# The first self-attention's causal mask is added by VectorE inside its maximum; filling products are added in other stages

## What was changed

The mask products of the first pass are gone, so that its score products start their banks themselves. The mask tile, of one block of 128 columns before, has a block of zeros ahead of the triangle now, so that one tile serves both query tiles. VectorE runs one fused pass for each head and query tile: scores plus mask, written back to PSUM, with the row's maximum as its second output. That makes four passes a step in place of two reductions, over 128 or 256 scores each. The second pass, with the keys on the partitions, is untouched. Besides, the numbers of filling products change in the first and third layers' self-attention reading stage, at the end of the cross-attention and ahead of the first mixture of experts.

```diff
@@ -214,7 +214,7 @@
     end = lay(end, ("oxo", [P, 4, P], F32), ("ono", [P, 4 * XR, XD], F32), ("rdo", [P, 4 * XR], F32))
     assert lay(mix, ("sx", [P, 4, S2], F32)) <= main
 
-    lay(top, ("ident0", [P, P], F32), ("causal0", [P, P], F32))
+    lay(top, ("ident0", [P, P], F32), ("causal0", [P, 2 * P], F32))
     end = max(end, lay(top, ("dBraw", [4 * R0, D], F32), ("dB", [4 * R0, D], F32R)))
     assert lay(at["wl"], ("dAraw", [P, F0, R0], F32)) <= at["wd"]
     assert end <= nc.sbuf_usable_end, (end, nc.sbuf_usable_end)
@@ -630,14 +630,14 @@
                 product(k, 0, 1)
                 if k == 0:
                     low_turned(k)
-                    keep_warm(3, 2)
+                    keep_warm(3, 4)
                 delta_weights(k)
-                keep_warm(3, 4 if k else 2)
+                keep_warm(3, 5 if k else 3)
                 turn_read(k, 0, 3, 0)
-                keep_warm(3, 2)
+                keep_warm(3, 3)
                 turn_read(k, 0, 3, 1)
                 if k:
-                    keep_warm_until(3, (2, wmc_ok(k, 1)))
+                    keep_warm_until(3, (0, wmc_ok(k, 1)))
                 projected(k, 0)
                 projected(k, 1)
                 if k == 0:
@@ -666,11 +666,6 @@
 
                 qks, kT, qT = v("qks0"), v("kT0"), v("qT0")
 
-                def diagonal(bank):
-
-                    blocks = ps[:, bank, :].rearrange("p (n q) -> p n q", q=P)
-                    return blocks[:, 0:4:3, :]
-
                 def scores(i):
 
                     g, bank = i // 2, 2 - 2 * (i % 2)
@@ -678,14 +673,11 @@
                         pe.wait_ge(*kx_ok(0, PAIRS))
                     if i >= 2:
                         pe.wait_ge(*max_ok(0, i - 1))
-                    for n in range(2):
-                        pe.matmul(diagonal(bank + n), identr[:, :], v("causal")[:, 0:P].unsqueeze(1).broadcast_to([P, 2, P]),
-                                  start=True, stop=True)
                     for qt in range(QT):
                         for n in range(2):
                             r = row(2 * (i % 2) + n)
                             mm = pe.matmul(ps[:, bank + n, qt * S:qt * S + (qt + 1) * P], qT[r, g, columns(qt)],
-                                           kT[r, g, 0:(qt + 1) * P], start=False, stop=True, skip_group_check=True)
+                                           kT[r, g, 0:(qt + 1) * P], start=True, stop=True)
                     mm.then_inc(s_ok.sem, 1)
 
                 def turn_maxima(g):
@@ -1137,6 +1129,8 @@
                     u, s = j // KT, j % KT
                     if 0 < j < NJ and s % 2 == 0:
                         key_masks(j)
+                    if j == NJ + 1:
+                        keep_warm(4, 2)
                     if j >= 2:
                         values(j - 2)
                     if j >= NJ:
@@ -1250,9 +1245,9 @@
                     for c in chunks:
                         pe.matmul(ps[:, u, :], xnT[:, c, columns(TILES[k][u])], base[:, c, :], start=(c == 0), stop=False)
 
-                keep_warm_until(2, (2, x_ok([2, 4][k], 1)), (3, mv_ok(j, 1)))
+                keep_warm_until(2, (2 if k else 5, x_ok([2, 4][k], 1)), (3 if k else 4, mv_ok(j, 1)))
                 for u in units:
-                    keep_warm(2, 1)
+                    keep_warm(2, 1 if u or k else 3)
                     turn_tile(TILES[k][u], xn_ok(j, u + 1))
                 pe.wait_ge(*mix_in(k, 32))
                 for u in units:
@@ -1917,10 +1912,14 @@
                     if g >= 3 and half == 0:
                         divided(g - 3)
                     dve.wait_ge(*s_ok(0, i + 1))
+                    if i == 0:
+                        dve.wait_ge(*const_ok(0, 1))
                     for qt in range(QT):
-                        h0 = g * GH + 2 * half
-                        ins = dve.tensor_reduce(qks[:, qt, 0, h0:h0 + 2, 3 * HD:3 * HD + 1],
-                                                ps[:, 2 - 2 * half:4 - 2 * half, qt * S:qt * S + (qt + 1) * P], AX.X, ALU.max)
+                        for n in range(2):
+                            scored = ps[:, 2 - 2 * half + n, qt * S:qt * S + (qt + 1) * P]
+                            ins = dve.tensor_tensor_reduce(scored, scored, v("causal0")[:, (1 - qt) * P:2 * P], 1.0, -3.0e38,
+                                                           ALU.add, ALU.max,
+                                                           qks[:, qt, 0, g * GH + 2 * half + n, 3 * HD:3 * HD + 1])
                     ins.then_inc(max_ok.sem, 1)
                 for g in range(NG - 3, NG):
                     divided(g)
@@ -2337,7 +2336,7 @@
 
             dve.wait_ge(*ident_ok(0, 1))
             dve.tensor_copy(identr[:, :], v("ident0")[:, :]).then_inc(constr.sem, 1)
-            dve.tensor_copy(v("causal")[:, :], v("causal0")[:, :]).then_inc(constr.sem, 1)
+            dve.tensor_copy(v("causal")[:, :], v("causal0")[:, P:2 * P]).then_inc(constr.sem, 1)
             dve.tensor_copy(v("ident3")[0:P // 2, :], v("ident0")[0:P // 2, 0:SLOT])
             for r in (P // 2, P - SLOT):
                 dve.tensor_copy(v("ident3")[r:r + SLOT, :], v("ident0")[r:r + SLOT, r:r + SLOT])
@@ -2575,16 +2574,17 @@
 
             c0, sel, ident0 = v("causal0"), v("sel"), v("ident0")
             pool.memset(ident0[:, :], 0.0)
-            pool.memset(c0[:, :], 0.0)
+            pool.memset(c0[:, P:2 * P], 0.0)
             pool.memset(sel[:, :], 1.0)
             pool.memset(v("powc")[:, :], -0.5)
             pool.memset(v("zero")[:, :].bitcast(F32), 0.0)
             step(pool.memset(v("minus")[:, :].bitcast(F32), -1.0))
-            pool.affine_select(out=c0[:, 0:P], in_=c0[:, 0:P], pattern=[[-1, P]], compare_op=ALU.is_ge,
+            pool.affine_select(out=c0[:, P:2 * P], in_=c0[:, P:2 * P], pattern=[[-1, P]], compare_op=ALU.is_ge,
                                fill=-1e30, base=0, channel_multiplier=1)
             pool.affine_select(out=ident0[:, :], in_=ident0[:, :], pattern=[[-1, P]], compare_op=ALU.not_equal,
                                fill=1.0, base=0, channel_multiplier=1).then_inc(ident_ok.sem, 1)
             pool.memset(v("ranked")[:, :, E:2 * E - 2], 1.0)
+            pool.memset(c0[:, 0:P], 0.0)
             step(pool.affine_select(out=sel[:, :], in_=sel[:, :], pattern=[[-C, SLOT]], compare_op=ALU.is_ge,
                                     fill=0.0, base=0, channel_multiplier=1))
             pool.affine_select(out=sel[:, :], in_=sel[:, :], pattern=[[C, SLOT]], compare_op=ALU.is_ge,
```

## The computation

```python
def attention(qkv_in, qkv_w, pos):
    q, k, v = jnp.split(qkv_in, 3, axis=-1)
    q = jnp.einsum('bli,oi->blo', q, qkv_w[0]).reshape(b, l, NH, HD)   # NH = 16, HD = 8
    ...
    q = rope(q, pos)
    k = rope(k, pos)
    scores = jnp.einsum('bqhd,bkhd->bhqk', q, k) / np.sqrt(HD)
    mask = jnp.tril(jnp.ones((l, l), dtype=bool))
    scores = jnp.where(mask, scores, jnp.float32(-1e+30))
    p = jax.nn.softmax(scores, axis=-1)
    o = jnp.einsum('bhqk,bkhd->bqhd', p, v)
...
x = x + L0_xattn(layernorm(x)); x = x + L0_ffn(layernorm(x))     # int4-like weights, low-rank part
x = x + L1_xattn(layernorm(x)); x = x + L1_ffn(layernorm(x))     # cross-attention to a context; mixture of experts
x = x + L2_xattn(layernorm(x)); x = x + L2_ffn(layernorm(x))     # as L0_xattn; mixture of experts
x = x + L3_xattn(layernorm(x)); x = x + L3_ffn(layernorm(x))     # cross-attention; fake-quantized feed-forward
```

## Where the time went without the edit

| what | value |
|---|---|
| median of 3 runs | 358.43 us (358.24 to 358.58) |
| profiled execution: its own time | 358.62 us |
| span of its slowest core (core 4) | 356.9 us |
| spans of cores 0 to 7 | 352.0, 355.4, 354.0, 353.4, 356.9, 356.6, 353.6, 352.7 us |
| mean granted TensorE clock of cores 0 to 7 | 1.000, 0.986, 0.989, 0.995, 0.981, 0.981, 0.995, 0.995 |
| TensorE matmul busy, core 4 | 326.3 us (91%), filling products 89.7 us of it |
| VectorE busy | 212.1 us (59%) |
| ScalarE busy | 184.1 us (52%) |
| GpSimd busy | 90.6 us (25%) |
| chain that ended last | TensorE 67%, VectorE 17%, ScalarE 7%, GpSimd 4% |

### Profiler output for the unedited kernel

The page is one execution under the profiler, slowest core; times in us unless marked ns, Lnnn a source line. Parts: engine busy times, 40 slices in busy tenths (PEclk is TensorE's granted clock), DMA queues, the critical chain, the costliest instruction groups (busy, mean ns, idle before and its releaser), DMA issues.

```text
span 356.9 us, 5936 instructions; the slowest of 8 cores (352.0 to 356.9 us)
## 1 busy us (share of the span) xinstructions
PE 326.3 (91%) x2196; PEld 213.1 (60%) x2196; DVE 212.1 (59%) x578; ACT 184.1 (52%) x320; POOL 90.6 (25%) x176
## 2 busy tenths in 40 slices
PE   6899999997999998999999979999998778999975
PEld 4686568775999964444444355676555545556344
DVE  7756557477476668867677343877342646755131
ACT  2384578575554554599999820265423106751010
POOL 7702224855234414001010043310120500011000
PEclk9988799999999999999999989999999999999999
DMA  7999997050000009991000000230000002720000
GB/s 180 301 268 322 300 279 153 2 208 2 1 2 0 2 2 233 340 343 58 2 2 1 2 0 1 75 135 3 0 0 2 0 0 77 237 101 0 2 0 15
DMA packets 12532, 32.56 MB, mean 91 GB/s; under 512 B 1348, under 2 KB 5076, under 8 KB 12248
## 3 DMA queue, kind: packets, MB, share of 16 engines
q1 hardware_dynamic: 12196, 32.17, 30.2%
q10 hardware_dynamic: 308, 0.02, 0.1%
HBM read 32.06 MB, written 0.13 MB: 90 GB/s over the span
## 4 chain that ended last, share of the span: by engine, by line
PE 67%; DVE 17%; ACT 7%; issue 5%; POOL 4%; DVEq 0%; POOLq 0%; ACTq 0%
PE ps L555 8%; PE ps L971 5%; PE ps L1066 4%; PE ps L1297 3%; PE ps L1108 3%; PE ps L868 3%; PE ps L1251 3%; PE ps L996 3%; PE ps L1197 3%; PE ps L1045 2%; PE ps L1079 2%; DVE stats L1789 2%; PE ps L1318 2%; POOL rstd L2361 2%; PE ps L1182 2%
## 5 line engine op out<-in xcount | busy, mean ns | idle before, releaser
L555 PE MATMUL ps<-zero 128*128 128x512 f32 x299 | 89.7, 420 | 9.9 <-POOL sel L2590 2.7
L555 PEld LDWEIGHTS ps<-zero 128*128 128x128 f32 x299 | 53.4, 196 | 27.0 <-issue 3.3
L2139 DVE CUSTOM_DVE_ANT_0 junk<-ps,mask_q 128x512 bf16<-128x512 f32 x64 | 41.2, 688 | 13.1 <-PE ps L1066 13.1
L1681 ACT ACTIVATE px<-ps 128x1024 f32<-128x1024 f32 x32 | 32.7, 1021 | 4.4 <-PE ps L1091 3.3
L1066 PE MATMUL ps<-kx,qt 64*128 64x512 f32 x64 | 24.5, 463 | 1.2 <-ACT qt L1378 0.2
L1091 PE MATMUL ps<-qm,kx 64*128 64x512 f32 x64 | 24.4, 468 | 0.1
L1108 PE MATMUL ps<-px,vx 128*32 128x256 f32 x256 | 20.0, 385 | 0.5 <-ACT px L1681 0.5
L2360 POOL TENSOR_SCALAR ve<-mv 128x1 f32<-128x1 f32 (+1 forms) x16 | 5.5, 343 | 53.1 <-DVE mv L1790 43.6
L1066 PEld LDWEIGHTS ps<-kx,qt 64*128 64x128 f32 x64 | 10.0, 184 | 13.4 <-DVE qst L2139 6.5
L2408 POOL TENSOR_TENSOR u<-sp 128x384 f32<-128x384 f32 x6 | 5.3, 888 | 47.0 <-DVE sp L2006 47.0
L1378 ACT ACTIVATE ps<-maskk 128x1024 f32<-128x1024 f32 x14 | 14.4, 1029 | 3.7 <-DVE qst L2139 3.3
(11 more groups left out here) (358 smaller groups left out, 766.0 us busy)
## 6 DMA issues: line engine op xcount, KB each, us to landing
wg<-in_wg SPq DMA_DIRECT2D x2, 1792.0 KB, 16.3
wu<-in_wu SPq DMA_DIRECT2D x2, 1792.0 KB, 25.4
wdn<-in_wd SPq DMA_DIRECT2D x2, 1792.0 KB, 10.3
mw<-in_mw SPq DMA_DIRECT2D x2, 1552.0 KB, 8.0
dq<-in_dq SPq DMA_DIRECT2D x1, 2816.0 KB, 25.7
gq<-in_gq SPq DMA_DIRECT2D x1, 2752.0 KB, 19.2
uq<-in_uq SPq DMA_DIRECT2D x1, 2752.0 KB, 16.5
rw<-in_rw SPq DMA_DIRECT2D x2, 758.0 KB
```

What stands on the lines that cost most here:

```text
L555: pe.matmul(ps[:, bank, :], v("zero")[:, 0:1].broadcast_to([P, P]), v("zero")[:, 0:1].broadcast_to([P, 4 * P]), start=True, stop=True)
L1681: act.activation(v("px%d" % (j % 4))[:, :, :], ps[:, bank:bank + 2, :], ACT.Exp).then_inc(px_ok.sem, 1)
L2139: dve.tensor_tensor_reduce(v("junk")[:, i % 2, :], ps[:, bank, :], mask, 1.0, -3.0e38, ALU.add, ALU.max, place).then_inc(xm_ok.sem, 1)
```

## Expected

Around the first self-attention TensorE was taken to end most waits, VectorE next, with VectorE's eight steps becoming the pace. From 358.4 us: - 1.0 (stage) - 0.9 (clock lift) + 0.3 (overruns) = 356.8 us, range 354.0 to 360.0.

## Timing with the edit

Change in run time: -0.45%.

The changed kernel takes 356.9 us (356.70 to 357.05), the kernel before 358.5 us (358.24 to 358.71). The ratio is 0.9955, with a 95% interval of 0.9935 to 0.9975: 1.6 us faster. Some executions on this chip have one die or both at a lower clock throughout a late stage and take several us longer; the times and ratios here are of executions without that, and where a kernel had no such execution no time is given.

What follows compares the result with a forecast made beforehand.

Steps and rivals of the forecast that it cites:

- TensorE has 4 us less to do, on its own chain: First self-attention: removing 16 mask products, 8 pairs of 0.50 to 0.80 us, saves TensorE some 4 us, nearly all on-chain.
- A step of VectorE, the row maxima of two heads, costs 1.35 us and not 1.02: First self-attention: four fused passes replace two reductions, +0.33 us for each of 8 steps, +2.6 us on VectorE.
- The stage is worth 1.0 us less: First self-attention: last turning of maxima 2 to 3 us earlier than on core 4, counted as only 1.0 us gained.
- The last turning of maxima: End of the first self-attention's maxima: forecast about 12 us after the first scores, against 15.1 us on core 4 before.
- may keep the clock low: First self-attention: emptier TensorE time may hold its clock down, so only 1.0 us is counted of 2 to 3 us.
- The filling products lift the clock of 0.72 in the read-in, worth 0.9 us: At 14 to 20 us, added filling products placed in waits should raise TensorE's clock from 0.72, gaining about 0.9 us.
- The filling ahead of the mixture: Added filling products before the first mixture of experts: the prediction named no gain for them there.
- 0.3 us for overrunning their waits: Added filling products that last longer than the wait they fill cost back some 0.3 us.
- The way to a slower kernel, at 1.7 us a step and with the low clock on every core: Self-attention: fused passes do not overlap, VectorE paces the stage 2.5 us later, kernel 360.5 us; chance of slower 0.27.

## Afterwards

### Why the prediction's total was right and two of its steps were wrong

The prediction said 356.8 us and the kernel took 356.9 us, but two errors cancelled.

**The main cause.** The kernel is 1.6 us faster because of the added filling products, which keep TensorE's clock at 2.4 GHz in two stretches where it fell to 1.2 GHz on several cores. With the filling products alone the kernel took 355.73 to 356.56 us in three executions, less than with the whole change (356.9 us). Over all profiled executions the clock fell in the first layer's read-in (14 to 20 us) on 16 of 32 cores with the old filling and ahead of the first mixture (204 to 214 us) on 7 of 32, and on none of 56 with the new filling, in either place. The moved mask, on top of the filling, costs: it lengthens its stage from 17.5 to 19.7 us before to 19.9 to 21.4 us. What the measured time pays for there are VectorE's fused passes: with the old reductions put back and the mask products still gone the kernel took 355.60 to 355.70 us. The time of the moved mask alone, without the new filling, stays open.

**TensorE has 4 us less to do, on its own chain: right, and of little use.** The slowest core's self-attention stage, from its first scores to the last turning of its outputs, is 21.4 us in place of 19.7. Ahead of it the first pair's 0.4 us shows (first scores at 24.8 us with the mask products kept, 24.4 without, on cores with the same filling). The products' absence is not worthless on the slowest core: with VectorE's old reductions it kept the longest stage at 20.1 us where it had been 20.5, and with the products put back beside the fused passes the longest stage grew to 22.2 us. It is far less than 4 us.

**A step of VectorE, the row maxima of two heads, costs 1.35 us and not 1.02: right in kind, a little high.** It costs 1.26 us. At a held clock this pace is worth 0.7 us of stage (18.2 against 17.5 us, both with mask products on TensorE), and 1.2 us of the kernel's time (355.7 us with reductions, 356.9 us with fused passes, both without mask products).

**The stage is worth 1.0 us less: wrong, and this is the step that failed.** The last turning of maxima was forecast some 12 us after the first scores; on the slowest core it comes 15.7 us after them (24.35 to 40.02 us). The loss is 1.3 us (1.7 us longer, less the 0.4 us) where a gain of 1.0 us was forecast. The sum was made at full clock, with "may keep the clock low" as a discount. The clock fell on all eight cores and not on four. With the maxima at VectorE's new pace and no mask products TensorE was busy for less of 26 to 30 us (2.93 of 4 us on core 0, where it had been 4.00), and then ran at 0.50, the 1.2 GHz level, until 40 to 46 us. Putting the mask products back as mere filling kept the clock at 1.00 on four of eight cores throughout and shortened their stage to 18.2 us, but not the time: the longest stage grew from 21.4 to 22.2 us, and the kernel took 358.06 to 359.57 us. Leaving them out with VectorE's old reductions still gave 0.50 from about 30 us, and 19.3 us at the median. The Trainium skill, page "TensorE: Matmul & The Clock Gate", section "What's actually happening", says that the clock's level follows how busy the engine has been of late; these runs agree in the count of cores (with the old reductions and the new filling, eight of eight fell without the mask products, at 3.1 of 4 us busy over 26 to 30 us, and two of eight with them, at 4.00; in a second profile three of eight), and show that it does not decide for the single core.

**The filling products lift the clock of 0.72 in the read-in, worth 0.9 us: right.** It rose to 1.00. The first scores come 1.7 us earlier on the slowest core, 1.3 us without the mask pair. With these products taken out of both read-ins of the whole change it took 358.06 us, 1.1 us more.

**The filling ahead of the mixture: not counted, the second miss.** The prediction charged the added products 0.3 us for overrunning their waits and gave them nothing there. The charge does not show: where the clock held, the first scores come at 24.8 us on four of five cores of the kernel before and on seven of eight with the filling products alone, and 6.6 us pass ahead of the mixture in both kernels. TensorE was at 0.61 over 210 to 214 us on the slowest core; the way to the mixture fell from 8.0 to 6.5 us there. Taking these products out of the whole change cost 0.4 us (357.35 us), at the edge of what the intervals can tell apart.

**The way to a slower kernel, at 1.7 us a step and with the low clock on every core: half of it came.** Every core did drop to the low clock in the stage. The fused passes did overlap, so that the 1.7 us a step did not come, and the filling elsewhere paid for the rest.

### What to carry to other kernels

Work on TensorE that looks like waste can be what holds its clock: before taking it out, look at how full the engine is around it. But filling is no free cure. Ahead of the self-attention and ahead of the mixture the added products took the clock's falls from 16 and 7 of 32 cores to none; in the self-attention 16 products put back held it on four cores of eight and made the slowest core later. Where the metric is the slowest of several cores, compare the spans and clocks of all of them, the median and the longest apart; here the mean core did not change (354.3 and 354.4 us), because what the filling gave it (352.3 us with the filling alone) the moved mask took back, and putting the 16 products back was a gain for the median core and a loss for the slowest. An edit that bundles two ideas needs each run alone: here the filling alone took 0.3 to 1.2 us less than the whole.

### What the runs showed of the hardware

- The same program on eight cores, with the same busy share, keeps the clock on some and not on others. With the filling products alone all eight had 4.00 of 4 us busy at 26 to 30 us and about 3.7 of 4 us at 30 to 34 us; six kept 1.00, two fell to the 1.2 GHz level.
- A low stretch can last: in the whole change the clock stays at 0.50 for 10 us on core 4, 14 us on core 0 and 17 us on core 5, though TensorE is then busy 3.6 to 4.0 of every 4 us, since the same work takes longer. Score products of 32 rows and 128 or 256 columns went from 0.33 to 0.47 us at the median.
- A fused add and maximum over PSUM, written back in place, lets the next one begin 0.25 us later for 128 columns and 0.38 us later for 256: by these two figures 0.13 us for each 128 columns and 0.12 us besides, an estimate. The Trainium skill, page "VectorE: DVE Perf Modes", section "Two Vector instructions with no wait between them", says that such a pass is two instructions, the second an accumulator read; the trace agrees (32 reads of 0.14 us), and here the read hid under the next pass.
